# Retention's last four slots unrolled, the next norms spread over them, and products that nobody reads put on TensorE

**Profiler page.** The page is one execution under the profiler, slowest core; times in us unless marked ns, Lnnn a source line. Parts: engine busy times, 40 slices in busy tenths (PEclk is TensorE's granted clock), DMA queues, the critical chain, the costliest instruction groups (busy, mean ns, idle before and its releaser), DMA issues. The chain is left out here.

```text
span 646.5 us, 19179 instructions
## 1 busy us (share of the span) xinstructions
PE 535.7 (83%) x6214; PEld 391.8 (61%) x6215; DVE 390.9 (60%) x1308; ACT 325.3 (50%) x851; POOL 258.3 (40%) x405
## 2 busy tenths in 40 slices
PE   5887884899999999697899999999979960398881
PEld 1344442667776776597766777777758950165661
DVE  2878886567776775766432567665555761056662
ACT  3555561565566566385343566666637740133330
POOL 1365563344443443565220222222124526225554
PEclk9999996999999999999855899999989985599995
DMA  8300079000000000000000000000000001120000
GB/s 208 97 10 13 12 192 319 2 2 3 3 3 2 0 1 1 2 1 2 2 2 1 2 3 3 2 1 0 2 2 2 2 1 41 54 66 23 15 20 9
DMA packets 18047, 18.18 MB, mean 28 GB/s; under 512 B 5006, under 2 KB 14991, under 8 KB 17819
## 3 DMA queue, kind: packets, MB, share of 16 engines
q1 hardware_dynamic: 16731, 15.20, 8.1%
q0 software_dynamic: 1248, 2.11, 1.0%
HBM read 15.19 MB, written 4.08 MB: 30 GB/s over the span
## 5 line engine op out<-in xcount | busy, mean ns | idle before, releaser
L988 DVE TENSOR_REDUCE mx<-bank 128x4 f32<-128x512 f32 (+1 forms) x128 | 65.9, 578 | 37.2 <-PE bank L706 37.1
L859 ACT ACTIVATE arena<-bank 128x512 f32<-128x512 f32 (+1 forms) x128 | 67.2, 595 | 7.7 <-PE bank L736 7.6
L1090 POOL TENSOR_TENSOR rs<-ve,mhalf 128x1 f32<-128x1 f32 x32 | 22.0, 688 | 101.6 <-DVE ve L968 101.6
L1104 POOL TENSOR_SCALAR_AFFINE_SELECT arena<-arena 128x512 f32<-128x512 f32 x64 | 38.8, 641 | 29.2 <-PE bank L760 22.4
L706 PEld LDWEIGHTS bank<-kT,qT 32*128 32x128 f32 x1024 | 33.3, 194 | 21.6 <-issue 19.2
L716 PEld LDWEIGHTS bank<-qT,kT 32*128 32x128 f32 (+1 forms) x1024 | 31.3, 170 | 20.2 <-DVE mx L988 19.5
L1022 DVE SCALAR_TENSOR_TENSOR oN<-twice,o 128x512 f32<-128x512 f32 x32 | 22.4, 699 | 34.4 <-PE bank L773 34.2
L716 PE MATMUL bank<-qT,kT 32*128 32x128 f32 (+1 forms) x1024 | 38.4, 288 | 3.9 <-DVE mx L988 3.9
L706 PE MATMUL bank<-kT,qT 32*128 32x128 f32 (+1 forms) x1024 | 38.6, 289 | 3.1 <-ACT arena L859 2.7
L760 PEld LDWEIGHTS bank<-arena,vv 128*32 128x32 f32 (+1 forms) x1024 | 29.1, 114 | 16.3 <-issue 11.9
L747 PE MATMUL bank<-arena,ones 128*32 128x512 f32 (+1 forms) x256 | 35.8, 633 | 2.2 <-ACT arena L859 2.2
(11 more groups left out here) (201 smaller groups left out, 1445.6 us busy)
## 6 DMA issues: line engine op xcount, KB each, us to landing
egu<-in_egu SPq DMA_DIRECT2D x1, 2816.0 KB, 12.0
sorted_x<-in_blank_rows SPq DMA_DIRECT2D x1, 1483.5 KB, 7.0
arena<-sorted_x SPq DMA_DIRECT2D x23, 64.5 KB
xT<-in_xT SPq DMA_DIRECT2D x16, 64.0 KB, 2.0
edn<-in_edn SPq DMA_DIRECT2D x2, 512.0 KB, 13.9
a1li<-in_a_li SPq DMA_DIRECT2D x3, 256.0 KB, 3.0
a2li<-in_a_li SPq DMA_DIRECT2D x3, 256.0 KB, 3.7
decay<-in_decay SPq DMA_DIRECT2D x1, 512.0 KB, 5.0
```

The costliest lines, as they stand in the source:

```text
L859: act.activation(E[p][0:TK, g, :], bS[g][0:TK, :], ACT.Exp).then_inc(P["ex"].sem, 1)
L988: dve.tensor_reduce(mx[p][:, g, :], bS[g][:, 0:HG * TK].rearrange("p (h t) -> p h t", h=HG), AX.X, ALU.max, negate=True).then_inc(P["max"] ...
L1090: pool.tensor_tensor(rs2[p][:, :], ve2[p][:, :], mhalf[:, 0:1], ALU.pow).then_inc(P["xp"].sem, 1)
L1104: pool.affine_select(EM[:, g, :].rearrange("p (h s) -> p h s", h=HG), E[p][:, g, :].rearrange("p (h s) -> p h s", h=HG), [[0, HG], [-1, S] ...
```

**Timings so far.**

| what | value |
|---|---|
| time, median of 3 runs (lowest to highest) | 651.81 us (642.97 to 667.42) |
| the profiled execution's own time, its span | 648.24 us, 646.5 us |
| TensorE (PE) busy | 535.7 us, 83% of the span |
| VectorE (DVE) busy | 390.9 us, 60% |
| ScalarE (ACT) busy | 325.3 us, 50% |
| GpSimd (POOL) busy | 258.3 us, 40% |
| mean granted clock of TensorE, as a share of full speed | 0.908 |

**Task.**

```python
# x: (16, 128, 128), ctx_512: (16, 77, 64)
x = _layernorm(x + retention(x))             # 8 heads, decay mask, per-head rms norm, silu gate, Wo
x = _layernorm(x + xattn_block(x, ctx_512))
x = _layernorm(x + experts(x))               # argmax router, 8 experts: silu(g) * u, then down
...
def xattn_block(xx, ee):
    x = _ln(xx, ln1)
    x = x + _mha(x, x, a1, causal=True)      # self-attention
    x = _ln(x, ln2)
    return x + _mha(x, ee, a2, causal=False) # cross-attention to the 77 context tokens
def _mha(x, y, ...):                         # 16 heads of 32
    xn, yn = _ln(x, lnx), _ln(y, lny)
    a = softmax(q @ k.T * 32 ** -0.5)        # self: later keys are zeroed after the softmax
    x_out = x + (a @ v) @ li1_w + li1_b
    return x_out + gelu(_ln(x_out, ln3) @ li2_w + li2_b) @ li3_w + li3_b
```

**Patch.** Retention's loop now ends at batch 12 and its last four slots are straight code. Over these, VectorE runs five slots of self-attention instead of four after the 16th, GpSimd three, ScalarE and TensorE with shifted counts. GpSimd's gate and eight of VectorE's steps in self-attention are rotated to the head of the next slot, which leaves the order in the steady state as it was; the MLP's leads move with them. TensorE gets products of a 128x128 identity with 512 columns into bank 6, which nobody reads: one before the first second-pass scores of self-attention, two before those of cross-attention, and 26 after the two products of the placing.

```diff
--- before.py
+++ after.py
@@ -99,11 +99,12 @@
         for t in range(begun, phase["peel"]):
             slot(batch_at(t, t % 2))
             lead_in(t)
-        if phase["peel"] < B:
-            with eng.Fori(phase["peel"] // 2, B // 2) as i:
+        unrolled = phase.get("unrolled_from", B)
+        if phase["peel"] < unrolled:
+            with eng.Fori(phase["peel"] // 2, unrolled // 2) as i:
                 slot(batch_at(i * 2, 0))
                 slot(batch_at(i * 2 + 1, 1))
-        for t in range(B, B + phase["skew"][name]):
+        for t in range(unrolled, B + phase["skew"][name]):
             slot(batch_at(t, t % 2))
             lead_in(t)
         if n + 1 < len(phases):
@@ -597,9 +598,9 @@
                 pool.tensor_tensor(rgate[p][:, :], rsg[:, :], gw[:, :], ALU.mult).then_inc(R["gate"].sem, 1)
 
             def slot(at):
+                gate(*at(1))
                 inverse_rms(*at(2))
                 inverse_deviation(*at(3))
-                gate(*at(0))
                 t, _ = at(0)
                 if isinstance(t, int) and t == 5:
                     pool.wait_ge(c_steps, 6)
@@ -635,6 +636,10 @@
             "av": 1, "li": 1, "res": 1, "r1": 1}.items()}
         masked = steps("a_masked", 4)
 
+        def keep_clock(pe, n):
+            for _ in range(n):
+                pe.matmul(bank[6][:, :], ident[:, :], mlp_w[0]["li2"][:, :], start=True, stop=True)
+
         def attention(name, w, src, self_attention, src_ready, freed, early_residual=None):
 
             TK, KC = (S, C) if self_attention else (CT, CC)
@@ -710,6 +715,11 @@
 
                 @per_batch
                 def scores_by_key(b, p):
+                    if isinstance(b, int) and b == 0:
+                        after(pe, b, freed["bO"])
+                        if self_attention:
+                            pe.wait_ge(ld["m1"], ld_n["m1"])
+                        keep_clock(pe, 1 if self_attention else 2)
                     wait(pe, P["max"], b)
                     for hg in range(HG):
                         for g in range(4):
@@ -1032,6 +1042,14 @@
 
                 def slot(at):
                     if self_attention:
+                        maximum(*at(5), 0)
+                        maximum(*at(5), 1)
+                        maximum(*at(5), 2)
+                        maximum(*at(5), 3)
+                        second_guarded(*at(3))
+                        divided(*at(7))
+                        high_part(*at(5))
+                        low_part(*at(5))
                         residual(*at(7))
                         guarded(*at(2))
                         statistics(*at(0))
@@ -1043,14 +1061,6 @@
                         seeds_times_denominators(*at(6))
                         second_mean_and_variance(*at(2))
                         seeds_times_values(*at(6))
-                        maximum(*at(4), 0)
-                        maximum(*at(4), 1)
-                        maximum(*at(4), 2)
-                        maximum(*at(4), 3)
-                        second_guarded(*at(2))
-                        divided(*at(6))
-                        high_part(*at(4))
-                        low_part(*at(4))
                     else:
                         mean_and_variance(*at(1))
                         normed(*at(2))
@@ -1424,11 +1434,13 @@
         retention = {"tensor": retention_tensor, "scalar": retention_scalar, "vector": retention_vector, "gpsimd": retention_gpsimd,
                      "peel": 6, "skew": skew_of(4)}
         phases = [retention, self_att, mlp1, cross_att, mlp2]
-        retention["lead"] = {"tensor": {2: 1, 3: 1}, "scalar": {2: 1, 3: 1}, "vector": {0: 2, 1: 2}, "gpsimd": {1: 2}}
+        retention["unrolled_from"] = 12
+        retention["lead"] = {"tensor": {1: 1, 2: 1, 3: 1}, "scalar": {1: 2}, "vector": {-4: 1, -3: 1, -2: 1, -1: 1, 0: 1},
+                             "gpsimd": {-2: 1, -1: 1, 0: 1}}
         self_att["lead"] = {"tensor": {1: 1, 2: 1, 3: 1}, "scalar": {1: 1, 2: 1}, "vector": dict.fromkeys(range(1, 7), 1),
                             "gpsimd": {0: 1, 1: 1, 2: 1, 3: 1}}
         mlp1["lead"] = {"tensor": {0: 1, 2: 1, 3: 1, 4: 1}, "scalar": dict.fromkeys(range(0, 5), 1),
-                        "vector": {-3: 1, -2: 1, -1: 1, 0: 1, 2: 1, 4: 1}, "gpsimd": {-1: 1, 0: 1, 1: 1, 3: 1, 4: 1}}
+                        "vector": {-5: 1, -4: 1, -3: 1, 0: 1, 2: 1, 4: 1}, "gpsimd": {-3: 1, 0: 1, 1: 1, 3: 1, 4: 1}}
         cross_att["lead"] = {"tensor": {1: 1, 2: 1, 3: 1}, "scalar": {1: 1, 2: 1}, "vector": {1: 1, 3: 1, 4: 1, 5: 1, 6: 1},
                              "gpsimd": {0: 1, 1: 1, 2: 1}}
 
@@ -1552,6 +1564,7 @@
                 sp.wait_ge(y_out[p], 16 * ((NT - p + 1) // 2))
 
         def experts_tensor(pe):
+            keep_clock(pe, 26)
             pe.wait_ge(placing, marks["eid"])
 
             def expert(b):
```

**Effect.** Change in run time: +1.6%.

| | before | changed |
|---|---|---|
| time, median of 10 runs (lowest to highest) | 645.69 us (640.01 to 673.69) | 653.03 us (651.23 to 662.32) |
| the profiled execution, its span | 648.24 us, 646.5 us | 653.7 us, 651.9 us |
| mean granted clock of TensorE | 0.908 | 0.932 |

The change makes the kernel slower: ratio 1.0164, 95% interval 1.0123 to 1.0205. The ratio compares undisturbed executions alone (640 to 648 us before, 651 to 656 us changed), so it is not the quotient of the two medians.

The account below looks back on a forecast made before the run. At each of the three changed places TensorE was taken to set the pace or stand still. The savings, 15 + 5 + 2 = 22 us off 651.8, gave a forecast of 630 us, between 615 and 647.

Parts of the forecast that it names:

- 15 us in cross-attention: Start of cross-attention: 307 matmuls take 32 us at clock 0.50, 17 us at the later pace; low clock costs about 15 us.
- 5 us at retention's end: Retention's end: TensorE stands 5.27 us for self-attention's first norm, which VectorE now works out earlier; 5 us off.
- 2 us at the experts: Placing: 26 products take 27 to 29 us in a 27.57 us wait, giving back about 3 us of slow experts, 2 net.
- if the clock then stays high, the 15 us are gained: Start of cross-attention: two unread products, about 2.1 us, fill the 1.78 us wait; a clock that holds gains 15 us.
- moved, not removed: Retention's end: VectorE's work stays but runs earlier between retention's last slots, so 5 us were taken off.

**Why the prediction was wrong.**

The forecast was 630 us, from 15 us in cross-attention, 5 us at retention's end and 2 us at the experts. The changed kernel took 653.03 us against 645.69 us before. **The main cause: the moved steps cost about 7 us, and the 15 us that were to pay for everything came only to 5 us in the profile, because the unread products filled TensorE's first wait of cross-attention and the clock fell at the next one.** Both halves are shown: with two more products in that next wait the changed kernel took 643.57 us, and the kernel before with the same 31 products and no moved step took 636.37 us, 7.2 us less.

*The step that failed* was the condition "if the clock then stays high, the 15 us are gained". TensorE's first wait there, 1.78 us for VectorE's first maxima, was filled by two products that nobody reads, and that this holds the clock up to the next wait was right: the MLP's group of eight matmuls right behind the second scores takes 1.16 us with the products, 1.82 us in the kernel before and 2.08 us in the changed kernel without products. But the forecast read one wait from the trace and did not look at the next. One batch later TensorE stands 1.61 to 1.62 us for the queries, which in ScalarE's order come behind a table load of 1.28 us and two exponentials of the first batch. In the kernel before, that batch already ran at the low clock and its wait showed as only 0.44 us. In all four kernels profiled with the 29 products and no more it opens to 1.6 us, and the first matmul group slowed by the low clock starts at most 2.1 us behind it. Cross-attention went from 172.2 to 167.2 us. With that wait filled it took 157.0 us, and with no moved steps 155.3 us: 16.9 us less than before, close to the 15 us forecast for a clock that holds.

*The size of the 15 us* was that of one execution, of 648.24 us. The kernel before took 640 to 674 us in ten executions, five of them 640 to 643 us, and the longer ones had the lower mean clock (in a later comparison 0.920 at 640.13 us, 0.876 at 674.10 us), so the low clock costs more in some than in others. With the clock held by 31 products and nothing moved, 636.37 us were 14.7 us below its median in the same comparison (651.02 us), but only some 4.5 us below the middle of its eight shortest executions there (639.58 to 643.02 us). Where those have their low time no trace shows.

*What stays open there* is how long the clock stays low once it has fallen. From the windows, the low time is (1 - granted share) x 2 x length: behind the same 1.6 us wait it was 6.8 us with the products alone (0.83 over 20 us), 27 us in the changed kernel, and 44 us with retention's end in the loop (0.83, 0.50 and 0.56 over 20 us each). Those 44 us are where the kernel with retention's end alone put back lost its time: it took 662.53 us, although its own section got shorter. With the fall gone, ten executions of either kernel lay within about 6 us.

*Retention's end*: forecast as 5 us off, since VectorE's work is "moved, not removed". It was moved onto the path. VectorE runs its program in order, so each slot of self-attention holds up retention's next batch (2.75 us at 99.6 us, waits for GpSimd among them), and the first scores cannot start before VectorE has given back the banks of retention's last batch. They waited 1.64 us for exactly that step, and the first maxima came at 124.2 us instead of 120.0; with retention's end back in the loop at 120.7 us, so 3.5 us are the cost of the moved end, about 1 us in retention's loop included. TensorE's own lead has a part in them: it put the projections ahead of retention's last products, which started some 2.4 us after their operand was ready. The run that put the end back moved both, so their shares are not shown. The 5.27 us that TensorE stood for the first norm are gone, but they were not what the first scores waited for last: the projections start at 112.2 us in both kernels.

*The eight rotated steps* were not priced at all. The order inside the steady state is unchanged (the residuals of the 2nd to the 13th batch follow each other in 9.2 to 10.1 us in both kernels), but a slot of the MLP is inserted between two slots, so the rotation, with the MLP's leads that moved with it, decides on which side of it the last divisions fall. TensorE then waited 3.79 us for the last one. With the steps rotated only at the start and those leads as before, self-attention took 157.4 us instead of 162.4, and the kernel 648.98 us. The MLP gives 1.5 to 2 us of that back (42.1 against 43.6 to 44.1 us).

*The placing*: forecast 2 us, measured 1.3 us in the changed kernel (from the last logits to the first normed tile 45.1 us instead of 46.4) and nothing in the others (46.1 to 46.5 us). The term was mis-sized in the product: 26 took 24.75 us, not 27 to 29, TensorE then stood 3.04 us, and the first expert pair still took 1.54 us.

*The rest*: 2.8 us of the 7.7 us in self-attention are a low clock right after its start (0.81 from 122 to 140 us, where before it was 1.00). It has the same size in the changed kernel without the products and in the kernel with the products and no moved steps (157.5 us against 154.7), so neither is needed for it. It comes behind a wait of TensorE of 2.13 us, for ScalarE's first exponentials and their table load. The kernel before has the same wait and kept its clock (TensorE, before and changed):

```profile
125.81 1.17 PE L706 MATMUL bank<-kT,qT 32*128 32x128 f32 x32 [2.13 <-ACT arena L859]
...
130.20 2.09 PE L711 MATMUL bank<-kT,qT 32*128 32x128 f32 x32 [2.13 <-ACT arena L869]
```

So a wait of this length alone does not decide whether the clock falls, and what does stays open. Open is also about 1 us in retention's loop, which the unrolled kernels lose before the first lead (from retention's first residual to its 12th, 62.4 us instead of 61.2). Another 0.6 us of the 4.2 us was lost before that first residual; with the products alone, which touch nothing there, it was 1.5 us, so this differs between executions.

**What to carry to other kernels.**

A wait that is filled to hold the clock moves the question to the next wait: walk the timeline on from it, and expect waits that a low clock had hidden to open once TensorE is faster; here the second wait decided over some 10 us. A step that a program has only at the first batch, as the table load here, makes a wait there that the later batches don't show. Before work of the next phase is spread over the end of this one, look at what the next phase's first instruction waits for last: here it was the very drain that the spread work delayed. A rotation of a pipeline's slot was free in its loop and not at its end, where other work is inserted between slots. And where a kernel's own executions are spread over 30 us, a saving that is read from one profile is that execution's.

**What the runs showed of the hardware.**

Being busy did not bring a low clock back at once: in the changed kernel TensorE was busy 19.56 of the 20 us from 340 us on, at a granted share of 0.50 (1.2 of 2.4 GHz), and in the kernel before 39.12 of the 40 us from 320 us on, at 0.50 throughout. The Trainium skill, "TensorE: Matmul & The Clock Gate", Part 1, says that "the default state is throttled, and activity releases the throttle"; in this stretch of the changed kernel the activity that the profile counts as busy did not release it for 27 us, and the measurement decides.

In cross-attention TensorE stood 1.6 to 1.8 us ahead of each of these falls, and the clock did not fall where that wait was filled. The same page of the Trainium skill, section "HAM oscillation — how this bites in real kernels", names idle time between groups of matmuls as what throttles again. The traces agree with it there, but not as a rule for one wait: in self-attention the kernel before stood 2.13 us and kept the full clock.
